# A recommendation tower on one core: products stored so that a fold is one VectorE operation, and two table loads issued by another queue

## Chip, core and metric

One NeuronCore of one Trainium2 chip runs the whole program. The metric is the device time of one execution in microseconds (us), the median of several.

## What is computed

Thirty-two tables are looked up for 1024 samples (64 numbers each, called a field). For each of the 496 pairs of fields (i, j) there is a 64x64 matrix w, and the pair gives one number per sample. The 496 numbers and 16 dense ones go through a small network. All of it is float32.

```python
e  = stack([tbl_f[ids[:, f]] for f in range(32)], axis=1)      # 1024 x 32 x 64
p, q = e[:, ids_x, :], e[:, ids_y, :]                          # 496 pairs x < y
z  = einsum('bpj,bpj->bp', einsum('bpi,pij->bpj', p, w), q)    # 1024 x 496
h  = concatenate([z, dense_ctx], axis=1)
h  = maximum(h @ W_top1 + b_top1, 0.0)                         # 512 -> 512
h  = maximum(h @ W_top2 + b_top2, 0.0)                         # 512 -> 256
y  = h @ W_top3                                                # 256 -> 1
```

## The kernel before, in words

The samples are cut into five stages (0 to 4) of 128, 128, 256, 256 and 256 columns. In each stage 31 steps are made (so 155 in all, and `is_fold(k)` is true for 28 of the 31). A step works on four "duos", which is eight pairs of 64-row matmuls. Every engine has its own program, written out by hand in `build`, and the engines meet at semaphores.

**The life of a step.** TensorE multiplies fields by weights into one of three double PSUM banks (`products_of_unit`, L619). VectorE multiplies what stands there by the partner fields and writes to `prod` in SBUF (`multiply_unit`: L516 for fold steps, where the partners come as `quarters`; L530 for the others). TensorE then sums over partitions, with a matmul against a matrix of ones, into the bank `zacc` (`sum_step`, L651). A unit is one fill of a double bank: 1024 columns, so a stage of 128 columns has one unit in a step and a stage of 256 has two. `parts(s)` is the number of duos in a unit, 4 and 2.

**Folds.** For a fold step the halves of each duo's products can be added first, so that TensorE sums 4 tiles and not 8. That adding is the fold. VectorE does it for the steps that `FOLDS_AT` names (L539; 38 steps in stages 1 to 3, of which 11 are in stage 1), and GpSimd for 26 steps of stage 4 (`POOL_FOLDED`, L384). In `prod` the two halves of a tile lie beside each other, in the order (tile, half, column), since `place` gives `(2 * unit + n) * parts(s) + part`. VectorE's fold is written as two operations, one for each four tiles:

```python
for f in range(2):
    both = products_at(s, k, QUAD * f, QUAD).rearrange("p (t h c) -> p t h c", h=2, c=cols)
    nc.vector.tensor_tensor(both[:, :, 0, :], both[:, :, 0, :], both[:, :, 1, :], ALU.add
```

**How fields arrive.** GpSimd issues 252 indirect DMAs (L377), one for a field and 128 samples. Couples of fields are taken in bundles (`BUNDLES`). TensorE transposes a bundle (L601), ScalarE copies it from PSUM to `xs` (L408), then makes `quarters` (eight copies for each group of four fields, L446) and `special` (four copies, L426 to L434). `SUMS_AT` and `FOLDS_AT` say after which step TensorE sums and VectorE folds which other step.

**The start.** Bundle 0 is couples 0 and 1 of stage 0 and needs four indirect DMAs (`gathered[0]`); bundle 1 needs the next four (`gathered[1]`). Bundle 2 (couples 4 and 5, `LOOKED_UP`) is not gathered: its four tables are loaded whole into `zs` and the rows are chosen by matmuls with one-hot matrices (L592) that VectorE makes (L489). ScalarE issues these four loads (L396), the last two after `gathered[0]`. SyncE loads weights: those of steps 0 and 1 at once, those of steps 2 to 4 after `tables_loaded[1]`. Before the transposes of bundle b TensorE does `CLOCK_KEPT[b]` matmuls of zeros (`keep_clock`, L577), 24 in front of bundle 0 and 4 in front of bundle 1. In the trace each float32 matmul stands as two records, so these are 48 and 8.

Of the kernel before, what the change touches and what calls it, by code (L numbers as in the profile page):

```python
# [15 lines left out]
QUAD = 4  # L16
# [14 lines left out]
LOOKED_UP = (4, 5)  # L31
# [3 lines left out]
K_ROWS, K_TILES = 125, 8  # L35
# [34 lines left out]

CLOCK_KEPT = (24, 4, 0, 0, 0, 0)

MLP_STAGE, MLP_AT = 3, (5, 7, 13, 19, 20, 22, 30)
LAST = len(STAGES) - 1
# [54 lines left out]
def parts(s):  # L129

    return COLS // STAGES[s][1]
# [7 lines left out]
def place(s, duo, n):  # L139

    unit, part = divmod(duo, parts(s))
    return (2 * unit + n) * parts(s) + part


# [71 lines left out]
def folds_before(s, k):  # L216
    return 2 * (sum(len(FOLDED[t]) for t in range(s)) + sum(n < k for n in FOLDED[s]))


def build(nc, out, ids, tables, wtiles, wtop1, btop1, wtop2, btop2, wtop3, dense_rows, eye, ones, ones4,  # L220
# [5 lines left out]
    with ctx:  # L226
# [36 lines left out]
        def table_at(n):  # L263
            return zs[0:K_ROWS, n // 2, n % 2 * COLS:(n % 2 + 1) * COLS]

        def one_hots(c):
# [57 lines left out]
        def _(sp):  # L324
# [12 lines left out]

            sp.wait_ge(tables_loaded[1], 16 * 2)
            for b in range(2, W_FIRST):
# [22 lines left out]
        def _(pool):  # L362
# [18 lines left out]
            for k in POOL_FOLDED:  # L381
                pool.wait_ge(drained, units_before(LAST, k + 1))
                both = products_at(LAST, k, 0, 2 * QUAD).rearrange("p (t h c) -> p t h c", h=2, c=STAGES[LAST][1])
                nc.gpsimd.tensor_tensor(both[:, :, 0, :], both[:, :, 0, :], both[:, :, 1, :], ALU.add  # L384
                                        ).then_inc(pool_folded, 1)

        @block.scalar
        def _(act):
            for c, j in enumerate(LOOKED_UP):
                if c == 0:  # L390

                    act.wait_ge(first_ids_loaded, 16)
                else:
                    act.wait_ge(gathered[0], 16 * 4)
                for f in range(2):
                    act.dma_start(table_at(2 * c + f), tables[2 * j + f].rearrange("(p t) e -> p (t e)", t=K_TILES)  # L396
                                  ).then_inc(tables_loaded[c], 16)

# [85 lines left out]
        def _(dve):  # L484
# [11 lines left out]
            def multiply_unit(s, k, u):  # L496
# [6 lines left out]
                if kind == "fold":  # L503
# [4 lines left out]
                    if n == 1:  # L508
                        to, of = to.rearrange("p (t c) -> p t c", c=cols), buffer(number)[:, :, 0:cols]
                        q = quarters[:, at, part:part + 1, 0:cols].to_broadcast([P, 2, cols])  # L510
                    else:

                        to = to.rearrange("p (t h c) -> p t h c", h=2, c=cols)
                        of = buffer(number).rearrange("p b c -> p (b c)").rearrange("p (t h c) -> p t h c", h=2, c=cols)
                        q = quarters[:, at:at + 1, :, 0:cols].to_broadcast([P, n, 2, cols])
# [17 lines left out]
            def fold(s, k):  # L533

                dve.wait_ge(drained, units_before(s, k + 1))
                cols = STAGES[s][1]
                for f in range(2):
                    both = products_at(s, k, QUAD * f, QUAD).rearrange("p (t h c) -> p t h c", h=2, c=cols)
                    nc.vector.tensor_tensor(both[:, :, 0, :], both[:, :, 0, :], both[:, :, 1, :], ALU.add  # L539
                                            ).then_inc(folded, 1)  # L540

# [21 lines left out]
        def _(pe):  # L563
# [59 lines left out]
            def sum_step(s, k):  # L623
# [19 lines left out]
                for part in range(rounds):  # L643
                    for g in range(QUAD):
                        if is_fold(k):
                            ones_at = window4[:, 28 - 4 * n:60 - 4 * n]
                            at = place(s, g // 2 * 2 + part, g % 2)
                        else:
                            ones_at = window[:, 30 - 4 * n - 2 * part:62 - 4 * n - 2 * part]
                            at = place(s, 2 * part + g // 2, g % 2)  # L650
# [164 lines left out]
```

## Time and profile before

| what | us |
|---|---|
| three runs | 422.29, 422.98, 424.00 (median 422.98) |
| the profiled execution, its own time | 422.35 |
| its span in the trace | 420.3 |
| TensorE busy | 405.1 |
| VectorE busy | 333.7 |
| GpSimd busy | 308.4 |
| ScalarE busy | 183.4 |

The profiled execution's time is 2.05 us above its span, which is what lies around it. PE is TensorE's matmul side and PEld its weight loads; DVE is VectorE, ACT ScalarE, POOL GpSimd, SP SyncE; SPq and ACTq are the DMA issues of SyncE and ScalarE. In a timeline "x" counts records that were merged, and the bracket tells the idle time before the first of them and what ended it.

### The profile page before, as it was taken

The page shows a single profiled execution, that of the slowest core. Times are in us where ns is not written, and L with a number is a line of the kernel's source. Part 1 is how long each engine was busy: PE and PEld are TensorE (multiplying, and loading weights), DVE is VectorE, ACT ScalarE, POOL GpSimd, SP SyncE. Part 2 cuts the span into 40 slices and gives each one's busy share as a digit, 9 for nine tenths or more (in the row PEclk, how much of TensorE's full clock was granted, in tenths as well). Part 3 has the DMA queues.
Part 4 walks back from the last instruction along what each step waited for, and adds up shares of the span by engine and source line. Part 5 has one row for each costly group of instructions (what it writes and reads, how often), then busy time and mean ns, then how long its engine had stood idle before and what let it go on. Part 6 is the DMA issues. An engine that isn't in the chain of part 4 may idle for free.

```text
span 420.3 us, 11627 instructions
## 1 busy us (share of the span) xinstructions
PE 405.1 (96%) x4822; PEld 298.0 (71%) x4822; DVE 333.7 (79%) x370; ACT 183.4 (44%) x506; POOL 308.4 (73%) x282
## 2 busy tenths in 40 slices
PE   8779998999999999999999999999999999999997
PEld 7668997998887677676765666657666677767542
DVE  1259767689988889999999799949899978999400
ACT  0497557390755365324752145515628454000022
POOL 6777777777777777777777777777777998959400
PEclk9899999999999999999999999999999999999999
DMA  4488666576658444445344354333444423320000
GB/s 144 122 277 277 189 194 201 147 212 204 199 131 269 124 115 129 132 122 126 102 106 121 76 127 100 103 78 103 121 104 102 132 76 101 125 77 2 2 2 0
DMA packets 32843, 53.34 MB, mean 127 GB/s; under 512 B 7644, under 2 KB 7908, under 8 KB 32664
## 3 DMA queue, kind: packets, MB, share of 16 engines
q1 hardware_dynamic: 24208, 43.31, 33.0%
q0 software_dynamic: 8064, 8.27, 10.4%
q10 hardware_dynamic: 520, 1.02, 0.7%
q8 instruction: 39, 0.64, 0.6%
q14 instruction: 12, 0.10, 0.1%
HBM read 52.57 MB, written 0.00 MB: 125 GB/s over the span
## 4 chain that ended last, share of the span: by engine, by line
PE 81%; ACT 9%; issue 3%; DVE 3%; DMA 2%; POOL 1%; ACTq 0%; DVEq 0%
PE pbuf L619 48%; PE zacc L651 19%; ACT quarters L446 5%; PE tps L601 4%; PE pbuf L658 3%; PE tps L658 3%; DVE prod L516 2%; PE tps L664 2%; PE pbuf L664 2%; DVE prod L539 1%; DMA rows<-tbl_d,idx 1%; ACT xs L408 1%; POOL rows L377 1%; DMA idx<-ids_d 0%; ACT L408 0%
## 5 line engine op out<-in xcount | busy, mean ns | idle before, releaser
L377 POOL DMA_INDIRECT rows<-tbl_d,idx x252 | 247.4, 982 | 78.7 <-issue 75.3
L516 DVE TENSOR_TENSOR prod<-pbuf,quarters 128x1024 f32<-128x1024 f32 x224 | 259.2, 1214 | 44.6 <-PE pbuf L619 29.8
L619 PE MATMUL pbuf<-xs,weights 64*128 64x256 f32 (+1 forms) x2480 | 245.4, 346 | 5.0 <-DVE prod L516 2.6
L619 PEld LDWEIGHTS pbuf<-xs,weights 64*128 64x128 f32 x2480 | 198.1, 189 | 48.8 <-issue 28.9
L651 PE MATMUL zacc<-prod,window 128*32 128x256 f32 (+1 forms) x1968 | 91.5, 332 | 2.1 <-ACT zs L452 1.8
L446 ACT ACTIVATE quarters<-tps 32x256 f32<-32x256 f32 (+1 forms) x256 | 86.0, 336 | 2.7
L651 PEld LDWEIGHTS zacc<-prod,window 128*32 128x32 f32 x1968 | 55.7, 110 | 32.3 <-issue 7.6
L384 POOL TENSOR_TENSOR prod<-prod 128x1024 f32<-128x1024 f32 x26 | 60.7, 2363 | 6.9 <-DVE prod L516 6.5
L408 ACT ACTIVATE xs<-tps 128x512 f32<-128x512 f32 (+1 forms) x33 | 18.6, 565 | 81.0 <-PE tps L601 80.8
L539 DVE TENSOR_TENSOR prod<-prod 128x512 f32<-128x512 f32 (+1 forms) x76 | 42.4, 607 | 0.1
L452 ACT ACTIVATE zs<-zacc 128x256 f32<-128x256 f32 (+1 forms) x15 | 5.1, 341 | 77.5 <-PE zacc L651 77.4
L601 PE MATMUL tps<-ident,rows 128*128 128x128 f32 x120 | 20.1, 287 | 2.3 <-DMA rows<-tbl_d,idx 2.3
L530 DVE TENSOR_TENSOR prod<-pbuf,special 128x512 f32<-128x512 f32 (+1 forms) x40 | 21.6, 571 | 0.3 <-PE pbuf L619 0.3
L601 PEld LDWEIGHTS tps<-ident,rows 128*128 128x128 f32 x120 | 12.5, 141 | 11.4 <-issue 10.7
L658 PE MATMUL tps<-zs,wt 128*128 128x512 f32 x32 | 14.8, 604 | 0.0
L658 PE MATMUL pbuf<-zs,wt 128*128 128x512 f32 x32 | 14.2, 598 | 0.0
L530 DVE TENSOR_TENSOR prod<-pbuf,xs 128x512 f32<-128x512 f32 (+1 forms) x20 | 11.4, 572 | 1.5 <-PE pbuf L619 1.5
L545 DVE TENSOR_TENSOR zs<-zacc,dense 128x256 f32<-128x256 f32 (+1 forms) x5 | 1.8, 363 | 12.4 <-PE zacc L651 12.4
L658 PEld LDWEIGHTS pbuf<-zs,wt 128*128 128x128 f32 x32 | 5.9, 190 | 7.4 <-issue 7.4
L460 ACT ACTIVATE h1s<-pbuf,b 128x512 f32<-128x512 f32 x4 | 2.7, 687 | 18.9 <-PE pbuf L658 18.9
L489 DVE TENSOR_TENSOR prod<-wt,numbers 125x1024 f32<-125x1024 int32 x4 | 4.6, 1219 | 7.9 <-DMA wt<-small_ids_d 7.9
L658 PEld LDWEIGHTS tps<-zs,wt 128*128 128x128 f32 x32 | 5.8, 190 | 7.1 <-issue 7.1
(34 smaller groups left out, 125.4 us busy)
## 6 DMA issues: line engine op xcount, KB each, us to landing
weights<-wtiles_d SPq DMA_DIRECT2D x155, 256.0 KB
rows<-tbl_d,idx POOLq DMA_INDIRECT x252, 2.9
wt<-wtop_d SPq DMA_DIRECT2D x1, 1024.0 KB
zs<-tbl_d ACTq DMA_DIRECT2D x4, 250.0 KB
dense<-dense_d SPq DMA_DIRECT2D x1, 512.0 KB, 4.5
wt<-wtop_d SPq DMA_DIRECT2D x1, 512.0 KB
wt<-small_ids_d SPq DMA_DIRECT2D x1, 256.0 KB, 6.2
idx<-ids_d SPq DMA_DIRECT2D x1, 112.0 KB
```

The source lines that it names most:

```text
L377: pool.indirect_dma_start(rows[:, c % ROWS_RING, f * EMBED:(f + 1) * EMBED], None, tables[2 * j + f], bass.IndirectOffsetOnAxis(ap=idx[:, ...
L384: nc.gpsimd.tensor_tensor(both[:, :, 0, :], both[:, :, 0, :], both[:, :, 1, :], ALU.add).then_inc(pool_folded, 1)
L408: nc.scalar.activation(xs[:, slot:slot + couples, 0:cols], of, ACT.Copy).then_inc(x_ready, 1)
L446: done = nc.scalar.activation(quarters[PART * n:PART * (n + 1), number % Q_RING, part, 0:cols], of[at:at + PART, n // 2 * cols:(n // 2 + 1 ...
L516: done = nc.vector.tensor_tensor(to, of, q, ALU.mult)
L530: done = nc.vector.tensor_tensor(to[:, :, h, :], of, q, ALU.mult)
L539: nc.vector.tensor_tensor(both[:, :, 0, :], both[:, :, 0, :], both[:, :, 1, :], ALU.add).then_inc(folded, 1)
L601: done = nc.tensor.transpose(tps[:, c * P:(c + 1) * P], rows[:, (start + c) % ROWS_RING, :], ident[:])
L619: done = nc.tensor.matmul(to[:, n, :], weights[a:a + EMBED, b % W_RING, duo * P:(duo + 1) * P], xs[a:a + EMBED, x_slot(s, i // 2), 0:cols] ...
L651: done = nc.tensor.matmul(zacc[32 * g:32 * (g + 1), 0:cols], ones_at, products_at(s, k, at, 1), start=(n == 0 and part == 0), stop=((n == ...
L658: done = nc.tensor.matmul(bank, wt1[:, kb, m * P:(m + 1) * P], zs[:, kb, h * COLS:(h + 1) * COLS], start=(kb == 0), stop=(kb == BLOCKS - 1))
L664: done = nc.tensor.matmul(bank, wt2[:, kb, m * P:(m + 1) * P], h1s[:, kb, :], start=(kb == 0), stop=(kb == H1 // P - 1))
```

## The change

- In a fold step the products are now laid out as all first halves (four tiles), then all second halves (four tiles). `fold_place` gives the place of a tile; `multiply_unit` writes by it and `sum_step` reads by it.
- A fold is one operation over 128x1024 (stages of 256 columns) or 128x512 (stages of 128), on VectorE and on GpSimd. `folded` counts one for a step, where it counted two.
- The last two table loads are issued by SyncE after `gathered[0]`. The weights of steps 2 to 4 follow them directly, without a wait for `tables_loaded[1]`. ScalarE issues the first two only.
- `CLOCK_KEPT` is (20, 8, ...) where it was (24, 4, ...).

```diff
-CLOCK_KEPT = (24, 4, 0, 0, 0, 0)
+CLOCK_KEPT = (20, 8, 0, 0, 0, 0)
...
+def fold_place(s, duo, n):
+
+    unit, part = divmod(duo, parts(s))
+    return QUAD * (duo % 2) + parts(s) * unit + n * parts(s) // 2 + part // 2
...
 def folds_before(s, k):
-    return 2 * (sum(len(FOLDED[t]) for t in range(s)) + sum(n < k for n in FOLDED[s]))
+    return sum(len(FOLDED[t]) for t in range(s)) + sum(n < k for n in FOLDED[s])
...
-            sp.wait_ge(tables_loaded[1], 16 * 2)
+            sp.wait_ge(gathered[0], 16 * 4)
+            for f in range(2):
+                sp.dma_start(table_at(2 + f), table_of(LOOKED_UP[1], f)).then_inc(tables_loaded[1], 16)
             for b in range(2, W_FIRST):
                 load_weights(b)
...
-                both = products_at(LAST, k, 0, 2 * QUAD).rearrange("p (t h c) -> p t h c", h=2, c=STAGES[LAST][1])
-                nc.gpsimd.tensor_tensor(both[:, :, 0, :], both[:, :, 0, :], both[:, :, 1, :], ALU.add
-                                        ).then_inc(pool_folded, 1)
+                first = products_at(LAST, k, 0, QUAD)
+                nc.gpsimd.tensor_tensor(first, first, products_at(LAST, k, QUAD, QUAD), ALU.add).then_inc(pool_folded, 1)
...
-            for c, j in enumerate(LOOKED_UP):
-                if c == 0:
-
-                    act.wait_ge(first_ids_loaded, 16)
-                else:
-                    act.wait_ge(gathered[0], 16 * 4)
-                for f in range(2):
-                    act.dma_start(table_at(2 * c + f), tables[2 * j + f].rearrange("(p t) e -> p (t e)", t=K_TILES)
-                                  ).then_inc(tables_loaded[c], 16)
+
+            act.wait_ge(first_ids_loaded, 16)
+            for f in range(2):
+                act.dma_start(table_at(f), table_of(LOOKED_UP[0], f)).then_inc(tables_loaded[0], 16)
...
-                        to = to.rearrange("p (t h c) -> p t h c", h=2, c=cols)
+                        to = products_at(s, k, 0, 2 * QUAD).rearrange("p (h t c) -> p t h c", h=2, c=cols)
+                        to = to[:, n * u:n * (u + 1), :, :]
...
-                for f in range(2):
-                    both = products_at(s, k, QUAD * f, QUAD).rearrange("p (t h c) -> p t h c", h=2, c=cols)
-                    nc.vector.tensor_tensor(both[:, :, 0, :], both[:, :, 0, :], both[:, :, 1, :], ALU.add
-                                            ).then_inc(folded, 1)
+                first = products_at(s, k, 0, QUAD)
+                nc.vector.tensor_tensor(first, first, products_at(s, k, QUAD, QUAD), ALU.add).then_inc(folded, 1)
...
-                            at = place(s, g // 2 * 2 + part, g % 2)
+                            at = fold_place(s, g // 2 * 2 + part, g % 2)
```

What this makes of the order of instructions is shown at three places. The line numbers of the changed kernel are a few higher (L408 became L413, L516 L523, L539 L544, L329 L338).

ScalarE at the very start, before and then in the changed kernel (`zs` takes the tables, the table load of L408 is of ScalarE's function table):

```order
L396 DMA zs<-tbl_d 125x512 [waits first_ids_loaded]
L396 DMA zs<-tbl_d 125x512
L396 DMA zs<-tbl_d 125x512 [waits gathered0]
L396 DMA zs<-tbl_d 125x512
L408 ACT_TABLE_LOAD
L408 ACTIVATE xs<-tps 128x2x128 [waits transposed]
```

```order
L402 DMA zs<-tbl_d 125x512 [waits first_ids_loaded]
L402 DMA zs<-tbl_d 125x512
L413 ACT_TABLE_LOAD
L413 ACTIVATE xs<-tps 128x2x128 [waits transposed]
```

The function table's load stood behind the wait for `gathered[0]` and two issues; now nothing but the first two issues is ahead of it.

SyncE at the start, before and then in the changed kernel:

```order
L335 DMA wt<-small_ids_d 128x512
L329 DMA weights<-wtiles_d 128x512
L329 DMA weights<-wtiles_d 128x512 [waits tables_loaded1]
L329 DMA weights<-wtiles_d 128x512 x2
L342 DMA idx<-ids_d 128x224 [waits gathered1]
```

```order
L344 DMA wt<-small_ids_d 128x512
L338 DMA weights<-wtiles_d 128x512
L349 DMA zs<-tbl_d 125x512 [waits gathered0]
L349 DMA zs<-tbl_d 125x512
L338 DMA weights<-wtiles_d 128x512 x3
L353 DMA idx<-ids_d 128x224 [waits gathered1]
```

Two table loads came in, and the three weight loads behind them no longer wait until the tables have landed.

VectorE in stage 1, from step 14 on, before and then in the changed kernel (L516 and L523 multiply, L539 and L544 fold):

```order
L516 TENSOR_TENSOR prod<-pbuf,quarters 128x1024 x2
L539 TENSOR_TENSOR prod<-prod 128x2x128 x4
L516 TENSOR_TENSOR prod<-pbuf,quarters 128x1024 x2
L539 TENSOR_TENSOR prod<-prod 128x2x128 x2
L516 TENSOR_TENSOR prod<-pbuf,quarters 128x1024
```

```order
L523 TENSOR_TENSOR prod<-pbuf,quarters 128x4x2x128 x2
L544 TENSOR_TENSOR prod<-prod 128x512 x2
L523 TENSOR_TENSOR prod<-pbuf,quarters 128x4x2x128 x2
L544 TENSOR_TENSOR prod<-prod 128x512
L523 TENSOR_TENSOR prod<-pbuf,quarters 128x4x2x128
```

Each fold is one row over a single run where it was two over a pattern of halves, and the multiply, which wrote one run of 1024 elements, now writes runs of a tile's columns to two places.

## Rows read from the trace of the kernel before

**Rows 1.** Page, part 1: busy us, share of the span, instructions.
```profile
PE 405.1 (96%) x4822; PEld 298.0 (71%) x4822; DVE 333.7 (79%) x370; ACT 183.4 (44%) x506; POOL 308.4 (73%) x282
```

**Rows 2.** Page, part 4: the chain that ended last, by engine.
```profile
PE 81%; ACT 9%; issue 3%; DVE 3%; DMA 2%; POOL 1%; ACTq 0%; DVEq 0%
```

**Rows 3.** Busy time by stretch: length, then engines, clock, DMA share, GB/s.
```profile
180.00:210.00 30.00, 30.00 (x332) 21.55 (x328) 29.71 (x36) 15.18 (x39) 23.15 (x23) 1.00 0.43 114
...
312.00:330.00 18.00, 18.00 (x182) 12.29 (x178) 18.00 (x21) 14.83 (x38) 14.54 (x14) 1.00 0.41 112
...
sum 360.00, PE 355.39 PEld 264.39 DVE 320.01 ACT 165.61 POOL 283.31; mean PE 39.49 PEld 29.38 DVE 35.56 ACT 18.40 POOL 31.48
```

**Rows 4.** Timeline of the first 30 us, TensorE and ScalarE: start us, us, what.
```profile
1.15 8.48 PE L577 MATMUL tps<-h2s 128*128 128x128 f32 x48 [1.15 <-DVE h2s L548]
...
11.62 0.41 PE L601 MATMUL tps<-ident,rows 128*128 128x128 f32 x2 [1.99 <-DMA rows<-tbl_d,idx]
12.20 1.28 ACT L408 ACT_TABLE_LOAD   x1 [12.20 <-DMA rows<-tbl_d,idx]
...
14.02 3.67 PE L619 MATMUL pbuf<-xs,weights 64*128 64x128 f32 x32 [1.99 <-ACT xs L408]
...
17.62 1.16 PE L577 MATMUL zacc<-h2s 128*128 128x128 f32 x8
...
18.61 0.38 PE L601 MATMUL zacc<-ident,rows 128*128 128x128 f32 x2
...
18.93 3.71 PE L592 MATMUL tps<-prod,zs 125*64 125x128 f32 x64
19.03 0.38 ACT L408 ACTIVATE xs<-zacc 128x256 f32<-128x256 f32 x1 [3.86 <-PE zacc L601]
...
22.84 0.38 ACT L408 ACTIVATE xs<-tps 128x256 f32<-128x256 f32 x1
...
24.41 2.06 PE L619 MATMUL pbuf<-xs,weights 64*128 64x128 f32 x32
```

**Rows 5.** Busy time of two single microseconds of the start, columns as in rows 3.
```profile
13.00:14.00 1.00, 0.00 (x0) 0.01 (x1) 0.56 (x1) 0.96 (x3) 0.70 (x2) 1.00 0.32 74
...
16.00:17.00 1.00, 1.00 (x14) 1.00 (x13) 0.00 (x0) 0.00 (x0) 0.94 (x1) 0.50 0.45 148
```

**Rows 6.** Timeline: last gather of bundles 0, 1, 3; bundle 3's transposes.
```profile
6.55 0.94 POOL L377 DMA_INDIRECT rows<-tbl_d,idx  x1 [0.30 <-issue]
...
13.55 0.94 POOL L377 DMA_INDIRECT rows<-tbl_d,idx  x1 [0.30 <-issue]
...
18.54 0.94 POOL L377 DMA_INDIRECT rows<-tbl_d,idx  x1 [0.30 <-issue]
...
24.07 0.41 PE L601 MATMUL zacc<-ident,rows 128*128 128x128 f32 x2 [1.43 <-DMA rows<-tbl_d,idx]
```

**Rows 7.** Groups by line and shape: count, busy us, mean ns of one.
```profile
L539 DVE TENSOR_TENSOR prod<-prod 128x512 f32<-128x512 f32 x54 | 34.4, 685 | 0.1
...
L489 DVE TENSOR_TENSOR prod<-wt,numbers 125x1024 f32<-125x1024 int32 x4 | 4.6, 1219 | 7.9 <-DMA wt<-small_ids_d 7.9
```

**Rows 8.** Timeline of two stretches in which TensorE waits behind VectorE.
```profile
94.19 2.36 DVE L516 TENSOR_TENSOR prod<-pbuf,quarters 128x1024 f32<-128x1024 f32 x2 [1.58 <-PE pbuf L619]
...
104.12 1.16 PE L619 MATMUL pbuf<-xs,weights 64*128 64x128 f32 x16 [0.64 <-DVE prod L516]
...
300.01 2.36 DVE L516 TENSOR_TENSOR prod<-pbuf,quarters 128x1024 f32<-128x1024 f32 x2 [0.61 <-PE pbuf L619]
302.29 1.28 DVE L539 TENSOR_TENSOR prod<-prod 128x512 f32<-128x512 f32 x2
...
311.69 1.13 PE L619 MATMUL pbuf<-xs,weights 64*128 64x256 f32 x8 [0.69 <-DVE prod L516]
```

**Rows 9.** Chain that ended last, in order of time: start us, us, what.
```profile
255.35 3.94 PE pbuf L619 x32
...
278.76 3.65 PE pbuf L619 x32
```

More of the change, by code:

```diff
@@ L264, in table_at, with table_of @@
             return zs[0:K_ROWS, n // 2, n % 2 * COLS:(n % 2 + 1) * COLS]
+        def table_of(j, f):
+            return tables[2 * j + f].rearrange("(p t) e -> p (t e)", t=K_TILES)
         def one_hots(c):
@@ L508, in multiply_unit @@
                     if n == 1:
-                        to, of = to.rearrange("p (t c) -> p t c", c=cols), buffer(number)[:, :, 0:cols]
+                        to = products_at(s, k, fold_place(s, u, 0), 2).rearrange("p (t c) -> p t c", c=cols)
+                        of = buffer(number)[:, :, 0:cols]
                         q = quarters[:, at, part:part + 1, 0:cols].to_broadcast([P, 2, cols])
                     else:
-                        to = to.rearrange("p (t h c) -> p t h c", h=2, c=cols)
+                        to = products_at(s, k, 0, 2 * QUAD).rearrange("p (h t c) -> p t h c", h=2, c=cols)
+                        to = to[:, n * u:n * (u + 1), :, :]
                         of = buffer(number).rearrange("p b c -> p (b c)").rearrange("p (t h c) -> p t h c", h=2, c=cols)
@@ L535, in fold @@
                 dve.wait_ge(drained, units_before(s, k + 1))
-                cols = STAGES[s][1]
-                for f in range(2):
-                    both = products_at(s, k, QUAD * f, QUAD).rearrange("p (t h c) -> p t h c", h=2, c=cols)
-                    nc.vector.tensor_tensor(both[:, :, 0, :], both[:, :, 0, :], both[:, :, 1, :], ALU.add
-                                            ).then_inc(folded, 1)
+                first = products_at(s, k, 0, QUAD)
+                nc.vector.tensor_tensor(first, first, products_at(s, k, QUAD, QUAD), ALU.add).then_inc(folded, 1)
             def keep_last_block(s):
```

## The prediction, made before the changed kernel ran

> **What bounds the kernel now.** I read the page's busy times first. TensorE is busy 405.1 us of a span of 420.3, VectorE 333.7 [rows 1]. The page's chain that ended last says the same from the other side: 81% of it is TensorE and only 3% VectorE [rows 2]. So an edit that shortens VectorE's work is worth what TensorE loses by waiting for it, not what VectorE saves.
>
> Next I read the busy times by stretch. From 30 to 390 us TensorE is busy 355.39 of 360 us (the sum in [rows 3]); all its visible idle time there is 4.6 us, for whatever cause. VectorE is busy 320.01 of 360 in it, but unevenly: 29.71 of 30 us from 180 to 210, and all 18 from 312 to 330 [rows 3]. Where VectorE is that full, TensorE is fed just in time.
>
> Last I read the start. Until about 30 us it isn't TensorE's rate that counts. TensorE transposes bundle 0 at 11.62, and then ScalarE loads its function table from 12.20 for 1.28 us, so that the first products start at 14.02. At 18.61 TensorE transposes bundle 1, ScalarE copies it at 19.03 after 3.86 us of idle time [rows 4], and from there ScalarE works without a gap: its second bundle comes at 22.84 [rows 4]. What the start is worth is therefore the moment at which ScalarE gets bundle 1, now 19.03, and not the moment of the first product.
>
> **The change, part by part.**
>
> *The fold in one operation.* Taken alone, a fold of 128x512 lasts 685 ns and there are two; the nearest single operation over 1024 elements with both inputs in SBUF is the one-hot comparison, 1219 ns [rows 7]. That would be 2 x 685 - 1219 = 151 ns for a step. But two folds behind one another take 1.28 us together, not 1.37, and two multiplies of 1024 take 2.36, not twice 1.22 [rows 8]: an operation starts while the one before still finishes. The second fold adds 1.28 - 0.68 = 0.60 us, and the second multiply 2.36 - 1.22 = 1.14. So in a busy VectorE a step pays 2 x 0.60 now and 1.14 then, a saving of about 0.07 us. I take that value, since where VectorE delays TensorE it is busy without a gap. Over all 38 steps it is 2.6 us of VectorE; by the isolated durations it would be 5.7. These are the two ends.
>
> The Trainium skill's page "VectorE: DVE Perf Modes" (section "The TRN2 errata") gives an fp32 tensor_tensor the duration (N + 151)/0.96 ns, which is 691 and 1224 ns here; the durations of rows 7 agree. By that rule alone the saving would be 157 ns for a step, an estimate, and 6.0 us in all. The rows on pairs speak against using it where operations follow one another, and they decide.
>
> How much reaches TensorE? Two stalls have folds ahead of them with VectorE busy throughout. At 104.12 TensorE waits 0.64 us; VectorE has run since 94.19 without a wait that counts, four folds among its work [rows 8]: 4 x 0.07 = 0.28 us. At 311.69 TensorE waits 0.69 us; since 300.01 there were three folds, the first at 302.29 [rows 8]: 3 x 0.07 = 0.2 us. Elsewhere TensorE isn't seen idle but goes slower: a group of 32 product records takes 3.94 us in the chain at 255.35 where it takes 3.65 at 278.76 [rows 9]. The chain has four such groups between 250 and 335 us, each about 0.3 us too long. With one or two folds ahead of each, and a gain that can be lost again at a later wait, I put all of these together at 0.3 us, between nothing and 1.2. Sum: 0.28 + 0.2 + 0.3 = 0.8 us.
>
> *The multiply's new destination.* The 224 multiplies of the fold steps write runs of 128 or 256 elements to two places where they wrote one run. Nearest rows: the fold of before reads and writes such spaced runs, and its 685 ns fit the 1219 ns of a plain 1024 [rows 7] at one rate, 534 ns for 512 more elements. So I cost it at nothing. What hides it if I am wrong is VectorE's idle time, and in the full stretches [rows 3] there is none. From above I take 60 ns for each, the price of starting one more operation (2 x 0.60 - 1.14).
>
> *GpSimd's folds.* They become plain runs too. GpSimd only folds in stage 4, no wait of TensorE there ends on it, and the chain there is TensorE's alone. Zero, whichever way its duration moves by a few per cent; what would be late next is the last sum of the program.
>
> *The start.* With the function table loaded early, ScalarE copies bundle 0 right when the transposes end: 11.62 + 0.41 = 12.03 and not 13.49, so the first products start near 12.6, 1.4 us sooner. TensorE then has the 32 product records, and 16 records of zeros where it had 8. At half the granted clock (0.50 in these microseconds [rows 5]) the products take 3.67 us, at the full clock 2.06 for the same 32 [rows 4]. The zeros take 1.16 us for 8 [rows 4], so 2.3 for 16. TensorE is ready for bundle 1 at 12.6 + 3.67 + 2.3 = 18.6 or, at the full clock, at 17.0. Now it gets there at 18.61. Whether that helps is decided by the rows of bundle 1. Their last gather ends on GpSimd at 14.49. For bundle 0 it was 7.49 and TensorE was released at 11.62, 4.1 us; for bundle 3 19.48 and 24.07, 4.6 us [rows 4, 6]. So the rows land at 18.6 to 19.1; in the trace they were there by 18.61. All that can be had is a few tenths: I take 0.1 us, between a gain of 0.3 and a loss of 0.5, since the three weight loads now run beside these gathers.
>
> SyncE's queue: the table loads are issued at about the same time as by ScalarE now. The weights of steps 2 to 4 come earlier, and are first used after bundle 3, so nothing is gained by it. Behind SyncE's new wait for `gathered[0]` stand only these loads, which waited for a later event before.
>
> Total: 0.8 + 0.1 = 0.9 us. The profiled execution took 422.35 us (span 420.3), so it would be 421.45; the median of the runs shown, 422.98, is 0.63 above it, and for a median I forecast 422.98 - 0.9 = **422.1 us**.
>
> **The rivals.**
>
> *A, nothing moves.* TensorE is busy 355.39 of 360 us, the stalls are absorbed or come back at the next wait, the rows of bundle 1 decide the start. For it: 81% of the chain is TensorE's. Against: two stalls with folds in front. 422.9 us.
>
> *B, the isolated price holds.* If a fold step saves 0.15 us also in a busy VectorE, the stalls give min(0.64, 4 x 0.15) = 0.6, min(0.69, 3 x 0.15) = 0.45, and the four slow groups all of their 1.2 us; with the start 2.35 us, so 420.6. For it: the durations of rows 7, and the skill's rule quoted above would give it as well. Against: the overlap in rows 8.
>
> *C, slower: the spaced writes cost.* Mechanism: each multiply (L523) lasts 60 ns longer. Place: the stretches in which VectorE has no slack [rows 3] and those of rows 8, some 72 multiplies. Price: 72 x 0.06 = 4.3 us, less the 0.9 gained: 426.4. It decides the sign from about 12 ns for a multiply on (0.9 / 72). Against: the fold's own spaced pattern runs at the full rate [rows 7].
>
> *D, the clock is low at the wrong time.* The granted clock is still 1.00 at 13 us and 0.50 at 16 [rows 5], that is 2.4 and then 1.2 GHz, after TensorE had been idle from 9.63 and again from 12.03 with 0.41 us of work between [rows 4]. With 20 matmuls of zeros in front and not 24 it falls idle about 1 us sooner. The Trainium skill ("TensorE: Matmul & The Clock Gate", Part 1) says that idleness brings the half rate and busy time lifts it; the trace agrees. If the half clock lasts or falls into the 64 one-hot records, which take 3.71 us at the full clock, they take 3.71 x 3.67/2.06 = 6.6. Begun at 18.93 they end at 25.5, and ScalarE, which wants bundle 2 at 22.84, loses 2.7 us: 422.1 + 2.7 = 424.8. Against: from about 12.6 on TensorE is busy without a break up to these records.
>
> *E, the edit doesn't act.* The function table might still load late. The order of instructions excludes a wait in front of it, so I give this no case of its own; it would cost the 0.1 us of the start.
>
> **How the numbers follow.** Forecast 0.45, A 0.22, B 0.15, C 0.06, D 0.12. A measurement of this kernel can tell 0.5% from no change, 2.1 us: 420.9 and 425.1 are the borders. Faster is B, 0.15. Slower is C and a sixth of D, 0.08. The rest, 0.77, lies within. The range goes from 420.0, which holds most of B, to 424.8, which holds most of D, and leaves C out. The forecast's own range is 421.2 to 422.9.
>
> **What would show it.** The groups by line: L544 38 times and not 76, near 1219 and 685 ns; L523 still at 1214 ns (C is wrong if it is). The stall at 104 us shorter by about 0.3, the one at 312 by about 0.2; B if they are gone. VectorE's busy time falls by 5 to 6 us, since busy times count the overlap, while the span falls by 1. At the start the table load before 6 us, the first products near 12.6, bundle 1's copy near 19.0; if it is under 18.5 or over 19.5 my reading of the gathers is wrong. The granted clock from 10 to 23 us decides D. A span over 2 us shorter with L523 unchanged would mean that TensorE lost far more behind VectorE than its idle time shows.

## The result: slower by 1.0%

| kernel | runs | median us | lowest to highest |
|---|---|---|---|
| before | 4 | 422.93 | 422.29 to 424.00 |
| changed | 4 | 427.93 | 426.21 to 428.33 |

The ratio is 1.0102, with a 95% interval from 1.0082 to 1.0122: the change costs 4.3 us (3.5 to 5.2); the two medians lie 5.0 apart. I had forecast 422.1 us within 420.0 and 424.8, and slower by over 0.5% with a chance of 0.08.

### The profile page after: what moved, and what is told of

It reads as the page before. It is cut to its first block, busy times and chain, and to the rows that moved or that the text cites. A ratio compares the mean times of both kernels' runs of the same rounds, so it can differ in the third digit from the quotient of the medians.

```text
span 426.0 us, 11589 instructions
## 1 busy us (share of the span) xinstructions
PE 409.0 (96%) x4822; PEld 300.1 (70%) x4822; DVE 330.9 (78%) x332; ACT 183.7 (43%) x506; POOL 313.3 (74%) x282
## 4 chain that ended last, share of the span: by engine, by line
PE 53%; POOL 28%; issue 10%; ACT 3%; DVE 3%; DMA 2%; DVEq 0%; POOLq 0%
PE pbuf L623 32%; POOL rows L388 26%; PE zacc L655 13%; PE pbuf L662 3%; PE tps L605 2%; DVE prod L523 2%; ACT quarters L451 2%; POOL prod L395 2%; PE pbuf L668 2%; DMA rows<-tbl_d,idx 1%; DVE prod L544 1%; DMA idx<-ids_d 0%; DVE prod L537 0%; ACT xs L413 0%; PE zacc L605 0%
## 5 line engine op out<-in xcount | busy, mean ns | idle before, releaser
L388 POOL DMA_INDIRECT rows<-tbl_d,idx x252 | 252.3, 1001 | 78.7 <-issue 76.2
L523 DVE TENSOR_TENSOR prod<-pbuf,quarters 128x1024 f32<-128x1024 f32 x224 | 259.2, 1215 | 53.1 <-PE pbuf L623 36.6
L623 PEld LDWEIGHTS pbuf<-xs,weights 64*128 64x128 f32 x2480 | 200.2, 191 | 47.5 <-issue 27.8
L655 PE MATMUL zacc<-prod,window 128*32 128x256 f32 (+1 forms) x1968 | 93.1, 333 | 4.7 <-POOL prod L395 1.9
L395 POOL TENSOR_TENSOR prod<-prod 128x1024 f32<-128x1024 f32 x26 | 60.7, 2362 | 7.6 <-DVE prod L523 7.4
L413 ACT ACTIVATE xs<-tps 128x512 f32<-128x512 f32 (+1 forms) x33 | 18.7, 566 | 91.9 <-PE tps L605 91.8
L544 DVE TENSOR_TENSOR prod<-prod 128x1024 f32<-128x1024 f32 (+1 forms) x38 | 39.6, 1060 | 0.1
```

The source lines that it names most:

```text
L388: pool.indirect_dma_start(rows[:, c % ROWS_RING, f * EMBED:(f + 1) * EMBED], None, tables[2 * j + f], bass.IndirectOffsetOnAxis(ap=idx[:, ...
L395: nc.gpsimd.tensor_tensor(first, first, products_at(LAST, k, QUAD, QUAD), ALU.add).then_inc(pool_folded, 1)
L413: nc.scalar.activation(xs[:, slot:slot + couples, 0:cols], of, ACT.Copy).then_inc(x_ready, 1)
L523: done = nc.vector.tensor_tensor(to, of, q, ALU.mult)
L544: nc.vector.tensor_tensor(first, first, products_at(s, k, QUAD, QUAD), ALU.add).then_inc(folded, 1)
L623: done = nc.tensor.matmul(to[:, n, :], weights[a:a + EMBED, b % W_RING, duo * P:(duo + 1) * P], xs[a:a + EMBED, x_slot(s, i // 2), 0:cols] ...
```

## The profile after

The profiled execution took 427.84 us, its span is 426.0 against 420.3, so it is 5.7 us longer. The first fence is the page: busy times, and the chain that ended last by engine.

```profile
PE 409.0 (96%) x4822; PEld 300.1 (70%) x4822; DVE 330.9 (78%) x332; ACT 183.7 (43%) x506; POOL 313.3 (74%) x282
...
PE 53%; POOL 28%; issue 10%; ACT 3%; DVE 3%; DMA 2%; DVEq 0%; POOLq 0%
```

VectorE has 38 instructions fewer and is busy 2.8 us less, which is 38 times the 0.07 us that I had put on a fold. But the chain has changed hands [rows 2]: GpSimd holds 28% of it and held 1%. GpSimd is also busy 4.9 us more, 313.3 us and not 308.4 [rows 1]. The groups by line and shape of the changed kernel say where (count, busy us, mean ns):

```profile
L388 POOL DMA_INDIRECT rows<-tbl_d,idx x252 | 252.3, 1001 | 78.7 <-issue 76.2 <-DMA idx<-ids_d 2.2 <-PE tps L605 0.3
...
L544 DVE TENSOR_TENSOR prod<-prod 128x1024 f32<-128x1024 f32 x27 | 32.3, 1215 | 0.1
```

All of it lies in the 252 gathers: 252.3 us, and 247.4 before. GpSimd issues them one behind the other with 0.3 us between, so each microsecond more on one moves all that follow. The timeline of the changed kernel from 305 us shows the cause, a fold of VectorE beside a gather (start us, us, what):

```profile
306.73 0.95 POOL L388 DMA_INDIRECT rows<-tbl_d,idx  x1 [0.30 <-issue]
307.79 1.21 DVE L544 TENSOR_TENSOR prod<-prod 128x1024 f32<-128x1024 f32 x1
307.98 1.84 POOL L388 DMA_INDIRECT rows<-tbl_d,idx  x1 [0.30 <-issue]
...
311.19 1.21 DVE L544 TENSOR_TENSOR prod<-prod 128x1024 f32<-128x1024 f32 x1
311.38 1.84 POOL L388 DMA_INDIRECT rows<-tbl_d,idx  x1 [0.30 <-issue]
```

A gather that starts inside a fold lasts 1.84 us here and not 0.95: it ends 0.82 us after the fold. The same two places in the kernel before:

```profile
305.75 1.28 DVE L539 TENSOR_TENSOR prod<-prod 128x512 f32<-128x512 f32 x2
305.94 1.31 POOL L377 DMA_INDIRECT rows<-tbl_d,idx  x1 [0.31 <-issue]
...
309.22 1.28 DVE L539 TENSOR_TENSOR prod<-prod 128x512 f32<-128x512 f32 x2
310.06 1.26 POOL L377 DMA_INDIRECT rows<-tbl_d,idx  x1 [0.30 <-issue]
```

Here VectorE is at it for as long, but in two operations. The gather at 305.94 meets the first of them, which lasts 0.68 us, and ends 0.82 us after it (305.75 + 0.68 + 0.82 = 307.25). The gather at 310.06 starts when the first is over, meets the second, and ends 0.82 us after that one. One fold in one piece holds a gather up for its whole length.

The same holds in the traces of all fourteen kernels of this document: every gather of more than 1 us, except the first of each kernel, ends 0.80 to 0.84 us after the end of a VectorE operation with both inputs in SBUF. VectorE's multiplies, which last as long (1215 ns) but read one input from PSUM, do not hold gathers up: beside eight of them, from 323.78 to 332.91 us in the changed kernel, each gather takes 0.94 or 0.95 us.

This is what GpSimd does at the end of its gathers, in the changed kernel, with TensorE:

```profile
330.57 0.95 POOL L388 DMA_INDIRECT rows<-tbl_d,idx  x1 [0.30 <-issue]
...
331.62 16.25 POOL L395 TENSOR_TENSOR prod<-prod 128x1024 f32<-128x1024 f32 x7
...
335.55 0.64 PE L655 MATMUL zacc<-prod,window 128*32 128x256 f32 x8
...
336.44 0.64 PE L655 MATMUL zacc<-prod,window 128*32 128x256 f32 x8 [0.25 <-POOL prod L395]
...
338.75 0.65 PE L655 MATMUL zacc<-prod,window 128*32 128x256 f32 x8 [1.67 <-POOL prod L395]
339.32 3.63 PE L623 MATMUL pbuf<-xs,weights 64*128 64x256 f32 x16
```

and in the kernel before:

```profile
325.63 0.94 POOL L377 DMA_INDIRECT rows<-tbl_d,idx  x1 [0.30 <-issue]
326.68 13.98 POOL L384 TENSOR_TENSOR prod<-prod 128x1024 f32<-128x1024 f32 x6
...
333.82 1.50 PE L651 MATMUL zacc<-prod,window 128*32 128x256 f32 x24
...
334.71 0.61 PE L651 MATMUL zacc<-prod,window 128*32 128x256 f32 x8
```

GpSimd's folds of stage 4 stand behind its last gather, and that gather starts at 330.57 and not 325.63, 4.94 us later. TensorE sums the three steps one behind the other, 8 records each, and each sum waits for its own fold. (The last row above is the third of the 24 records' three groups by itself.) Before, GpSimd had the third fold done at 326.68 + 3 x 2.33 = 333.7, and the third sum starts at 334.71. In the changed kernel the third fold ends at 331.62 + 3 x 2.33 = 338.6 and its sum starts 0.15 us later, at 338.75, so in the kernel before the slack was 1.0 - 0.15, about 0.9 us. Folds that come 4.9 us late are more than this slack and the 1.7 us by which TensorE itself is late there (335.55 and not 333.82). What is left, 2.3 us, is what TensorE loses: from the first of the three sums to the third it takes 3.20 us and not 0.89. The trace shows 1.9 us of it as idle time (0.25 and 1.67). Then the 16 product records behind the wait take 3.63 us where such a group takes 2.00, since the clock has fallen. The 5.7 us between this pair of executions are thus, but for rounding, 1.7 before the sums, 2.3 in them and 1.6 behind them. Busy time by stretch of the changed kernel (the clock is the third number from the right):

```profile
336.00:340.00 4.00, 2.08 (x24) 0.96 (x22) 1.89 (x2) 0.00 (x0) 4.00 (x3) 0.91 0.17 66
340.00:344.00 4.00, 4.00 (x24) 2.84 (x22) 2.22 (x2) 0.43 (x1) 4.00 (x3) 0.67 0.00 1
```

The other part is at the start, where bundle 1 comes late. The timeline of the changed kernel:

```profile
11.45 0.56 PE L605 MATMUL tps<-ident,rows 128*128 128x128 f32 x2 [3.88 <-DMA rows<-tbl_d,idx]
12.04 0.38 ACT L413 ACTIVATE xs<-tps 128x256 f32<-128x256 f32 x1 [7.49 <-PE tps L605]
...
12.57 3.79 PE L623 MATMUL pbuf<-xs,weights 64*128 64x128 f32 x32 [0.56 <-ACT xs L413]
...
13.35 0.95 POOL L388 DMA_INDIRECT rows<-tbl_d,idx  x1 [0.31 <-issue]
...
16.28 3.05 PE L581 MATMUL zacc<-h2s 128*128 128x128 f32 x16
...
19.65 0.41 PE L605 MATMUL zacc<-ident,rows 128*128 128x128 f32 x2 [0.32 <-DMA rows<-tbl_d,idx]
```

The first products start at 12.57, 1.45 us sooner [rows 4], as forecast. But bundle 1 is transposed at 19.65 and not 18.61, 1.04 us later: its last gather ends at 14.30, and TensorE waits for the rows until 19.65, 5.35 us. That wait was at most 4.1 us before [rows 4, 6]. From 14 to 18 us the DMA engines were busy for 0.96 of the time in the changed kernel and for 0.49 before, as the weights of steps 2 to 4 now move there. The rest of the 1.7 us isn't explained by bundle 1; part of it lies in the sums near 45 us (see the last section).

## The experiments

"Before" below is the kernel before, run beside the others on the same chip: its medians there were 423.2 to 423.5 us. The changed kernel's row is that of the result above, where before had 422.93, so for differences to it the ratios are safer than the medians.

| kernel | median us | ratio to before | 95% interval |
|---|---|---|---|
| changed | 427.93 | 1.0102 | 1.0082 to 1.0122 |
| e1_fold_only | 428.88 | 1.0129 | 1.0109 to 1.0150 |
| e2_start_only | 424.68 | 1.0033 | 1.0015 to 1.0051 |
| e3_fold_two | 424.54 | 1.0034 | 1.0020 to 1.0047 |
| e4_zeros_24_4 | 427.16 | 1.0101 | 1.0084 to 1.0118 |
| e5_two_gated | 422.56 | 0.9992 | 0.9976 to 1.0007 |
| e6_sum_later | 426.48 | 1.0069 | 1.0051 to 1.0087 |
| e7_fold_four | 425.74 | 1.0056 | 1.0039 to 1.0073 |
| e8_gated_zeros_28_12 | 422.57 | 0.9984 | 0.9969 to 0.9998 |
| e9_onehots_late | 422.42 | 0.9988 | 0.9971 to 1.0005 |
| e10_two_folds_fewer | 423.95 | 1.0023 | 1.0008 to 1.0039 |
| e11_before_onehots_late | 423.94 | 1.0012 | 0.9996 to 1.0029 |
| e12_merged_relieved | 423.13 | 0.9985 | 0.9966 to 1.0003 |

### Which part costs: e1, e2, e3

**e1_fold_only** is the change without its start; ScalarE issues all four table loads again, which the cut leaves out.

```diff
-CLOCK_KEPT = (20, 8, 0, 0, 0, 0)
+CLOCK_KEPT = (24, 4, 0, 0, 0, 0)
...
-            sp.wait_ge(gathered[0], 16 * 4)
-            for f in range(2):
-                sp.dma_start(table_at(2 + f), table_of(LOOKED_UP[1], f)).then_inc(tables_loaded[1], 16)
+            sp.wait_ge(tables_loaded[1], 16 * 2)
...
```

> The changed kernel with the start of before (tables by ScalarE, weights of steps 2 to 4 after the tables, 24 and 4 matmuls of zeros). Theory P: VectorE's fold of 1.2 us has both inputs in SBUF and holds up GpSimd's gathers for longer than two folds of 0.68 us; the last gather comes 5 us late, GpSimd's folds of stage 4 start late and TensorE waits for them. So about 3 us over before, 426, with the last gather near 330.5 us against 325.6 and a wait of TensorE on GpSimd near 336 us. Rival S: all of the loss is the start and this kernel takes 422 to 423 us.

Measured: 428.88 us, 5.5 over before where I had expected 3. The last gather starts at 330.92, as expected. The loss is larger than in the changed kernel because TensorE, which transposes bundle 1 1.4 us sooner here (18.29 us), waits for GpSimd for longer. Waits of TensorE in this kernel from 325 to 425 us (total, times, longest):

```profile
PE zacc L659 <- POOL prod L393: 3.4, 2, 1.7
PE zacc L659 <- DVE prod L541: 0.9, 1, 0.9
```

The clock then is low for longer too (0.50 from 340 to 344 us). So the fold alone costs as much as the whole change, and the two parts of the change don't add: once GpSimd is the bound, the loss at the start shortens the wait.

**e2_start_only** is the kernel before with the other part. The diff is the start's part of the change itself (the first, fourth and sixth pieces of the one shown ahead, without `fold_place` and the folds).

> The kernel before with only the start of the changed one. Theory P: 1 to 2.6 us over before (bundle 1's copy at 20.1 us, not 19.0, and what else came up before 60 us), so 424 to 425.5; last gather where it was, 325.6 us, no wait of TensorE on GpSimd. Rival S: 428, as much as the changed kernel.

Measured: 424.68 us, 1.4 over before, with the gathers 246.6 us in all and no wait on GpSimd. Theory P's range holds, and rival S is out. In its profiled execution bundle 1 is transposed at 19.07, only 0.46 us later than before; most of what it loses lies near 30 us and in the sums near 45 us, and why is not shown.

**e3_fold_two** keeps the layout and the start, and folds in two pieces.

```diff
-                first = products_at(s, k, 0, QUAD)
-                nc.vector.tensor_tensor(first, first, products_at(s, k, QUAD, QUAD), ALU.add).then_inc(folded, 1)
+                for f in range(0, QUAD, 2):
+                    first = products_at(s, k, f, 2)
+                    done = nc.vector.tensor_tensor(first, first, products_at(s, k, QUAD + f, 2), ALU.add)
+                done.then_inc(folded, 1)
```

> The changed kernel, new layout, start of the changed one, but VectorE folds a step in two operations of half the size over plain runs. Theory P: gathers as in before (247.4 us in all), last gather at 325.6, no wait on GpSimd: 424 to 425.5, as e2_start_only. Rival L: the new layout itself (spaced writes of the multiply, TensorE's reads) costs the time, and it stays at 427 to 428.

Measured: 424.54 us, the same as e2_start_only. Its groups by line:

```profile
L388 POOL DMA_INDIRECT rows<-tbl_d,idx x252 | 246.2, 977 | 78.8 <-issue 76.2
```

The gathers are back at 246.2 us and the last one starts at 324.51. The new layout costs nothing, neither the multiply that writes to two places nor TensorE's reads: my rival C is out. Nothing but the cut of each fold in two is different from the changed kernel, and it is worth 3.4 us by the medians, 2.9 by the ratios.

### How the held-up gathers cost time: e6, e7, e10

**e6_sum_later** moves the first sums of stage 4.

```diff
-    ((7, 3), (10, 8), (13, 12), (16, 15), (19, 16), (21, 17), (22, 19), (24, 20), (26, 21), (28, 24), (38, 31)),
+    ((8, 3), (10, 8), (13, 12), (16, 15), (19, 16), (21, 17), (22, 19), (24, 20), (26, 21), (28, 24), (38, 31)),
```

> The changed kernel, with the first sums of stage 4 (steps 0 to 2) after step 8 and not 7. GpSimd's last gather stays 5 us late. If the loss of the fold is that TensorE waits 1.9 us there and then runs at the half clock for 16 product records (3.56 us and not 1.93), both go and it takes 424.5, like e3_fold_two. If late folds only push the wait to the next sums, it stays at 427 to 428.

Measured: 426.48 us, 1.5 less than the changed kernel, between the two expectations. The half clock is gone, the wait isn't. TensorE from 339 us:

```profile
339.06 0.64 PE L655 MATMUL zacc<-prod,window 128*32 128x256 f32 x8 [1.03 <-POOL prod L395]
...
346.03 1.50 PE L655 MATMUL zacc<-prod,window 128*32 128x256 f32 x24 [1.08 <-DVE prod L523]
348.35 0.64 PE L655 MATMUL zacc<-prod,window 128*32 128x256 f32 x8 [0.81 <-POOL prod L395]
```

The wait comes in three pieces of about 1 us, and TensorE works between them. The first two ended when GpSimd's third and sixth folds must have (331.93 + 3 x 2.33 = 338.9 and 331.93 + 6 x 2.33 = 345.9), although the second is put down to VectorE, which had long been done. So the wait is pushed on, but cut up, and so the clock stays up. The 1.5 us are near the 1.6 that the 16 records lost at the half clock.

**e10_two_folds_fewer** takes two folds from GpSimd.

```diff
 POOL_FOLDED = (
-    0, 1, 2, 3, 4, 5, 7, 8, 10, 11, 12, 13, 14, 15, 16, 17, 18, 20, 21, 23, 24, 25, 26, 27, 28, 29
+    2, 3, 4, 5, 7, 8, 10, 11, 12, 13, 14, 15, 16, 17, 18, 20, 21, 23, 24, 25, 26, 27, 28, 29
 )
```

> The changed kernel, but GpSimd doesn't fold steps 0 and 1 of stage 4; TensorE sums all eight tiles of them, 2 x 0.43 us more. If GpSimd, 5 us late, is the bound from its last gather on, the wait of 1.9 us and the half clock after it go: 427.9 - 3.5 + 0.9 = 425.3, with no wait on GpSimd. If GpSimd isn't what limits, only the 0.9 us are added: 428.8.

Measured: 423.95 us, 4.0 less than the changed kernel by the medians, 3.3 by the ratios. The gathers are as slow as ever (253.0 us in all, the last at 331.20), yet no wait on GpSimd is left. The folds in one piece thus do no harm by themselves; they harm because GpSimd had about 0.9 us to spare, and it is 4.9 us late. I had expected 425.3. My sum put the wait and the clock at 3.5 us, and TensorE lost 2.3 + 1.6 = 3.9 there; what is left of the difference is not beyond the scatter between runs of this kernel (422.7 to 424.9).

This kernel also shows what the fold in one operation gains. Between the transposes near 50 us and those at 326 us TensorE takes 275.85 us in e3_fold_two and 274.72 in e10_two_folds_fewer. GpSimd's folds, in which the two also differ, all come after 326 us. The first two rows are of e3, the last two of e10:

```profile
50.15 0.44 PE L607 MATMUL tps<-ident,rows 128*128 128x128 f32 x2
...
326.00 0.66 PE L607 MATMUL tps<-ident,rows 128*128 128x128 f32 x4
```

```profile
50.99 0.44 PE L605 MATMUL tps<-ident,rows 128*128 128x128 f32 x2
...
325.71 0.66 PE L605 MATMUL tps<-ident,rows 128*128 128x128 f32 x4
```

That is 1.1 us for the merged fold, and it repeats. From the transposes near 108 us to those at 326, the six profiled kernels with one operation for a fold all take 217.2 us, the seven with two take 218.1 to 218.2. In the changed kernel this gain was there too, and the waits behind GpSimd's late folds took more than it gave.

**e7_fold_four** cuts the fold in four (`range(QUAD)` with one tile each in the loop of e3).

> The changed kernel with VectorE's fold in four operations of 128x256 (128x128 in stage 1). The other end of the dose: if a gather is held up for the rest of the one fold that it meets, the gathers' sum falls below the 246.2 us of two operations, to about 243 to 245 (252.3 with one), and the last gather ends near 324. VectorE pays 0.07 us for each operation more, 38 x 2 x 0.07 = 5 us over two operations. Time 424.5 to 426. If the hold-up goes by the summed time of folds and not by the length of one, the gathers stay at 246 or rise.

Measured: 425.74 us, and the gathers take 247.9 us and not fewer. The 1.2 us over e3 are VectorE's: from the transposes near 108 us to those at 326 TensorE takes 1.8 us more than in e3, and it never waits for GpSimd. My dose rule for the gathers was too simple, as the timeline of this kernel shows where two steps are folded behind one another:

```profile
318.46 2.77 DVE L545 TENSOR_TENSOR prod<-prod 128x256 f32<-128x256 f32 x8
318.76 3.28 POOL L388 DMA_INDIRECT rows<-tbl_d,idx  x1 [0.30 <-issue]
```

Eight folds in a row keep one gather for 3.28 us, until 0.81 us after the last of them. VectorE starts the next of these short operations while the last one finishes (2.77 us for eight, 0.34 from start to start, at 419 ns for one). But two folds of 685 ns overlap as well, by 0.08 us, and at 305.94 the gather got through between them. In this kernel too most gathers that are held up get through behind the first operation they meet: 19 of 30, and the other 11 only behind the second to the eighth. What decides between the two I can't tell from this; that it isn't simply the length of one operation is shown.

### The start: e4, e5, e8, e9, e11, e12

**e4_zeros_24_4** is the changed kernel with `CLOCK_KEPT = (24, 4, 0, 0, 0, 0)`.

> The changed kernel with 24 and 4 matmuls of zeros as before. Theory P: bundle 1's transposes no longer wait behind 3.05 us of zeros at the half clock; its copy comes at about 19.0 to 19.5 and not 20.1, so 0.6 to 1.1 us less than the changed kernel, 427. Rival: the rows of bundle 1 land late because the weights now run beside them; then its copy stays at 20.1 and the time at 427.9.

Measured: 427.16 us. TensorE is ready for bundle 1 at 17.1 us and waits for its rows:

```profile
19.55 0.66 PE L605 MATMUL zacc<-ident,rows 128*128 128x128 f32 x2 [2.48 <-DMA rows<-tbl_d,idx]
20.15 6.41 PE L596 MATMUL tps<-prod,zs 125*64 125x128 f32 x64
```

So it isn't the zeros that hold bundle 1 up, but its rows; the rival was right. In addition, the clock fell in that wait of 2.48 us, and the 64 one-hot records took 6.41 us at 1.2 GHz. This is my rival D, with its price (6.6 us), in a kernel other than the one that I had it for. The time shows little of it since GpSimd is the bound here.

**e5_two_gated** is e3 with SyncE's old wait put back behind the table loads.

```diff
             for f in range(2):
                 sp.dma_start(table_at(2 + f), table_of(LOOKED_UP[1], f)).then_inc(tables_loaded[1], 16)
+            sp.wait_ge(tables_loaded[1], 16 * 2)
```

> e3_fold_two, and SyncE waits for the tables (as before) between their loads and the weights of steps 2 to 4. Theory W (the weights beside the gathers delay bundle 1's rows, which came 5.2 us after their last gather and not 4.1): TensorE transposes bundle 1 at 18.3 to 18.7 us and not 19.55, and the time falls from 424.5 to about 423.3, that of before. Rival Z: the rows come late because of the tables on SyncE's queue, or the zeros at the half clock hold TensorE up; then the transposes stay near 19.5 and the time at 424.5.

Measured: 422.56 us, 2.0 less than e3, the same as before. The timeline of this kernel:

```profile
13.91 0.95 POOL L389 DMA_INDIRECT rows<-tbl_d,idx  x1 [0.30 <-issue]
...
18.24 1.31 SPq L338 DMA_DIRECT2D weights<-wtiles_d  x3
18.54 0.41 PE L608 MATMUL zacc<-ident,rows 128*128 128x128 f32 x2 [0.15 <-DMA rows<-tbl_d,idx]
```

The rows are there 3.7 us after the last gather's end at 14.86, with the weights issued at 18.24. In e3, the kernel that differs by this wait alone, it was 4.7 us (14.81 to 19.55), and in the changed kernel 5.35. The tables still come over SyncE's queue, and the zeros are still 20 and 8, so neither is the cause: rival Z is out, theory W stands. The Trainium skill ("DMA: Bandwidth & Descriptors", "Queues, rings and completion order") says that a DMA engine takes turns between the queues that have work for it, a packet at a time. The longer landing beside more work on the weights' queue fits that; the order of the packets themselves I haven't read.

**e8_gated_zeros_28_12** is e5 with `CLOCK_KEPT = (28, 12, 0, 0, 0, 0)`.

> e5_two_gated with 28 and 12 matmuls of zeros, so that TensorE is busy up to about 10 us and again from the first products to bundle 1. If the granted clock falls because of the idle time before bundle 0, it stays at 1.00 from 10 to 20 us now, the first 32 product records take 2.1 us and not 3.7, and bundle 1 is transposed as soon as its rows are there, 18.3 to 18.7: 423 us, at best 1 under before. If the clock falls all the same, the zeros end after 19 us and it is 424 to 425.

Measured: 422.57 us, 0.9984 (0.9969 to 0.9998), the only version whose interval lies just below that of before, though its median is that of e5. The reason that I gave is refuted: the clock was 0.50 from 13 to 15 us all the same, and the 32 product records took 3.50 us, where the full clock needs 2.06 [rows 4]. Bundle 1 was transposed at 18.71.

**e9_onehots_late** and **e11_before_onehots_late** let VectorE make the one-hot matrices later, e9 in e5 with 28 and 4 matmuls of zeros, e11 in the kernel before.

```diff
             dve.wait_ge(numbers_loaded, 16)
+            dve.wait_ge(transposed, 1)
```

> e5_two_gated with 28 and 4 matmuls of zeros, and VectorE makes the one-hot matrices only after the transposes of bundle 0. Both inputs of these four operations are in SBUF, and two gathers take 1.7 and 2.0 us beside them and not 0.94. Theory P: the gathers of bundle 1 take 0.94 us each, the last ends at 12.5 and not 14.4 us, the rows are there near 16.6 and bundle 1's copy comes at 17.0 to 17.5 and not 19.0. So 421 to 421.5, 1.5 to 2 us under before. Rival: the slow gathers there have another cause (the table loads on the same DMA engines); then nothing moves, 422.6.

Measured: 422.42 us, not the 421 to 421.5 expected. The timeline of e9:

```profile
10.52 0.94 POOL L389 DMA_INDIRECT rows<-tbl_d,idx  x1 [0.30 <-issue]
11.77 0.94 POOL L389 DMA_INDIRECT rows<-tbl_d,idx  x1 [0.30 <-issue]
...
12.52 4.63 DVE L495 TENSOR_TENSOR prod<-wt,numbers 125x1024 f32<-125x1024 int32 x4 [11.52 <-PE tps L609]
...
13.02 1.55 POOL L389 DMA_INDIRECT rows<-tbl_d,idx  x1 [0.30 <-issue]
...
14.87 1.97 POOL L389 DMA_INDIRECT rows<-tbl_d,idx  x1 [0.30 <-issue]
...
28.53 0.41 PE L609 MATMUL tps<-ident,rows 128*128 128x128 f32 x2 [1.76 <-DMA rows<-tbl_d,idx]
```

The hold-up moves with VectorE's operations with both inputs in SBUF: the gathers near 9 and 11 us, 1.92 and 1.96 us long in the kernel before, take 0.94 now, and the two beside the one-hots at 13.02 and 14.87 take 1.55 and 1.97. Both end 0.82 us after a comparison does. That is the mechanism a second time, with another instruction than the fold. Bundle 1 is copied at 17.84 and not 19.0, but bundle 4's rows are not there before 28.5, TensorE waits 1.76 us for them, and the gain is given back.

> The kernel before, with nothing changed but that the one-hot matrices are made after the transposes of bundle 0. Theory P: bundle 1's gathers end 1.9 us sooner; TensorE gets to bundle 1 only at 18.6 since the first products and the zeros are ahead of it, so the copy stays at 19.0 and the time at 423.3, but GpSimd's last gather ends 1.9 us sooner (323.7). Rival as for e9_onehots_late.

Measured: 423.94 us, 1.0012 (0.9996 to 1.0029), no difference; but the last gather starts about where it did (GpSimd's folds begin at 325.79 and not 326.68), not 1.9 us sooner as expected, since the one-hots now hold up two later gathers (1.21 and 1.97 us at 12.79 and 14.30).

**e12_merged_relieved** is e10 with the wait of e5 and the zeros of e8.

> The fold in one operation as in the change, GpSimd without the folds of steps 0 and 1 of stage 4 (e10), the weights of steps 2 to 4 after the tables (e5) and 28 and 12 matmuls of zeros (e8). If the loss consists of just the two causes found, late gathers at stage 4 and late rows of bundle 1, both are gone: no wait of TensorE on GpSimd, bundle 1's copy at 18.9 to 19.2, and 422 to 422.8 us, equal to before or up to 1 us under it. If one of them is not what it seems, it stays near 424.

Measured: 423.13 us, 0.9985 (0.9966 to 1.0003): no difference to before can be told, and there is no wait on GpSimd though its gathers took 253.0 us. In the profiled execution bundle 1 was copied at 20.67 and not by 19.2: the clock stayed at 0.50 from 12 to 18 us and the 24 records of zeros took 3.81 us. That one step missed.

## Why the prediction was wrong

**GpSimd's folds, "Zero, whichever way".** This is the step that failed. I asked whether GpSimd's own instructions become faster or slower, and they don't (2362 ns and 2363). I didn't ask what VectorE's longer operation does to GpSimd's gathers, nor how early GpSimd is at stage 4. Both stood in the trace of before. The page's busy time put GpSimd at 308.4 us [rows 1], and its gathers run without a break up to the folds; a gather beside the one-hot comparisons took about twice its 0.94 us; and 1.0 us lay between the third fold's end and TensorE's sum. I had looked for waits of TensorE on GpSimd and found none, and took that for room. It cost 3.4 us in the changed kernel (e3; 2.9 by the ratios), and the fold's part of the change alone cost 5.5 (e1).

The Trainium skill names this pair of engines ("GPSIMD Engine Reference", "Key points"): GpSimd shares its SBUF interfaces with VectorE and contends with VectorE's instructions that have two SBUF inputs. The rows at 307.98 and, moved with the one-hots, at 13.02 and 14.87 us agree, with a gather's issue as the instruction of GpSimd that is held up.

**The start, "a loss of 0.5" as the far end.** The mechanism was right, the size was off. I had the rows of bundle 1 land 4.1 to 4.6 us after their last gather; they landed after 5.35, and after 4.7 to 5.1 in e2, e3 and e4. I had named the three weight loads beside them, but took the landing of bundle 3 [rows 6] as the worst case. It costs 1.4 us in e2 (0.6 to 2.2 by the interval), and e5 has all of it back. Of the time in e2's profiled execution only 0.5 us is seen at bundle 1 itself.

**The fold's saving, 0.8 us.** Right, and a little low. VectorE's busy time fell by 2.8 us for 38 folds, 0.07 each (my own term, 2 x 0.60 - 1.14, gives 0.06), and from 50 to 326 us TensorE gained 1.1 us by it (e10 against e3). It did not come where I had looked for most of it. The two stalls were to give back 0.28 and 0.2 us; the idle time in front of them went from 0.64 to 0.57 and from 0.69 to 0.62 us [rows 8], 0.07 each, as if one fold counted and not three or four. The rest came where TensorE isn't seen idle but goes slower. One forecast tied to it was wrong: I wrote that VectorE's busy time would fall by 5 to 6 us, but it counts overlapping operations once. In the time of a kernel the gain is too small for these runs to show.

**The multiply's new destination, nothing.** Right: 1215 ns and 1214, and e3 equals e2.

**The rivals.** A, B and C are out. C had the right sign and the wrong place. D took place, in e4, at the forecast price, and in a smaller form behind 339 us in the changed kernel, behind a wait that I hadn't seen.

## What to carry to other kernels

Before an operation of VectorE with both inputs in SBUF is made longer, look at what GpSimd does beside it: if it issues gathers, each that starts inside it is held up until it is over, and a queue without gaps passes every delay on to its end. An engine that nobody waits for isn't an engine with slack; the slack is the time between its result and the first reader, and here it was about 0.9 us in 420. And a transfer that is issued earlier than needed isn't free: put behind the one that is waited for, as in e5, the same loads cost nothing.

## What I had not expected of the hardware

- A gather of 0.94 us that starts inside a VectorE operation with both inputs in SBUF lasts until 0.82 us after the end of it: 1.84 us for a fold of 1.21, 1.31 us for the first of two folds of 0.68, but 3.28 us behind eight short folds in a row (2.77 us). A gather that starts just before such an operation isn't held up: in the changed kernel one started at 136.74, a fold ran from 136.82 to 138.04, and the gather took 0.94 us.
- The clock cost almost as much as the wait that brought it down: with 1.9 us of idle time ahead of them, the next 16 product records ran at 1.2 GHz and took 1.6 us more. In e6 the waits were 2.9 us in sum, in three pieces of about 1 us, and the clock stayed at 2.4 GHz.
- More zeros ahead of bundle 0, ending at 9.6 us and not 7.6, did not keep the clock up through the idle time before it: it was at 0.50 from 13 us in e8 as well.
- In stage 0 the 128 sum records near 45 us took 3.70 us before and in e5, e8 and e9, and about 4.0 to 5.1 us in the others, in e2 with 1.05 us in which TensorE waited for nothing that the profile shows. I have no cause for it. With one profiled execution of each kernel it can't be told apart from the scatter of 2 to 3 us between runs of one kernel.
